# Splitting ScalarE's exponential and lower branch into two column parts in a graph attention kernel

**Profiler page.** How to read it: one execution, slowest core, us unless ns; L and a number is a source line. 1 busy time by engine, 2 the same in 40 slices (tenths; PEclk the granted TensorE clock), 3 DMA queues, 4 the chain that set the end, 5 groups by cost and what they waited for, 6 DMA issues and landing times.

```text
span 2131.3 us, 52400 instructions
## 1 busy us (share of the span) xinstructions
PE 1723.3 (81%) x15380; PEld 1487.6 (70%) x15380; DVE 1606.0 (75%) x3375; ACT 1289.5 (61%) x2335; POOL 1174.3 (55%) x1197
## 2 busy tenths in 40 slices
PE   5788887877787568888888888888888888888887
PEld 4577776776676457777777777777777777777764
DVE  6999997888787547777777766767777777777776
ACT  5156678777877446666666655656666666666651
POOL 4146777777671265555555556555555555556520
PEclk9999998999998779999999999999999999999999
DMA  4145678887882433333333333333333333333321
GB/s 115 39 100 123 138 142 153 159 150 148 147 157 66 134 108 108 109 109 108 109 107 108 109 105 106 109 107 106 108 109 109 108 108 108 109 110 110 109 57 31
DMA packets 142000, 237.54 MB, mean 111 GB/s; under 512 B 27997, under 2 KB 92849, under 8 KB 141914
## 3 DMA queue, kind: packets, MB, share of 16 engines
q0 software_dynamic: 49632, 143.79, 27.1%
q1 hardware_dynamic: 89128, 91.13, 17.8%
q10 hardware_dynamic: 3154, 1.60, 0.4%
HBM read 186.67 MB, written 10.68 MB: 93 GB/s over the span
## 4 chain that ended last, share of the span: by engine, by line
PE 52%; issue 9%; another core or an unknown queue 2%; ACT 1%; DVE 1%; DMA 0%; ACTq 0%; POOL 0%; POOLq 0%; DVEq 0%
PE ps L1300 11%; PE ps L1306 10%; PE ps L1301 10%; PE ps L1280 8%; PE psA L1318 5%; PE ps L1275 4%; PE ps L1285 2%; PE ps L1042 1%; PE ps L1053 0%; PE ps L1050 0%; PE psA L1061 0%; ACT h_hi L1352 0%; DVE x L1114 0%; DMA ga<-table_a,idx 0%
## 5 line engine op out<-in xcount | busy, mean ns | idle before, releaser
L1253 POOL DMA_INDIRECT ga<-table_a,idx x784 | 764.8, 976 | 542.2 <-PE ps L1306 236.5
L1356 ACT ACTIVATE h<-ps 128x512 bf16<-128x512 f32 x392 | 233.9, 597 | 474.2 <-PE ps L1306 342.5
L1300 PE MATMUL ps<-wm_hi,h_hi 128*128 128x256 f32 x1568 | 430.1, 303 | 87.4 <-issue 68.1
L1301 PE MATMUL ps<-wm_lo,h_hi 128*128 128x256 f32 x1568 | 404.9, 288 | 68.3 <-issue 67.7
L637 POOL DMA_INDIRECT head_n<-scr_eye,row_at x250 | 321.6, 1286 | 221.6 <-PE psC L683 100.3
L1427 DVE SCALAR_TENSOR_TENSOR rest<-ps,h 128x512 f32<-128x512 f32 x392 | 269.9, 691 | 218.9 <-ACT h L1356 202.1
L1300 PEld LDWEIGHTS ps<-wm_hi,h_hi 128*128 128x128 f32 x1568 | 301.7, 192 | 159.7 <-issue 120.5
L1301 PEld LDWEIGHTS ps<-wm_lo,h_hi 128*128 128x128 f32 x1568 | 302.3, 193 | 82.3 <-issue 81.9
L1306 PE MATMUL ps<-wm_hi,h_lo 128*128 128x256 f32 x1568 | 278.3, 287 | 38.9 <-issue 35.6
L1432 DVE TENSOR_TENSOR h<-rest,h 128x512 bf16<-128x512 f32 x392 | 269.4, 687 | 51.4 <-issue 29.9
L1421 DVE SCALAR_TENSOR_TENSOR h_lo<-ps,h_hi 128x512 fp32r<-128x512 f32 x392 | 264.6, 691 | 20.1 <-ACT h_hi L1352 13.3
(11 more groups left out here) (193 smaller groups left out, 2540.4 us busy)
## 6 DMA issues: line engine op xcount, KB each, us to landing
dstb<-scr_dst SPq DMA_DIRECT2D x196, 126.0 KB
cnt<-stage SPq DMA_DIRECT2D x125, 195.3 KB
cnt<-stage SPq DMA_DIRECT2D x125, 109.9 KB
ga<-table_a,idx POOLq DMA_INDIRECT x784
bw<-table_b SPq DMA_DIRECT2D x196, 63.0 KB
table_b<-cnt SPq DMA_DIRECT2D x12, 336.0 KB
head_n<-scr_eye,row_at POOLq DMA_INDIRECT x250
table_a<-pr SPq DMA_DIRECT2D x12, 224.0 KB
```

What stands on the lines that cost most here:

```text
L1253: pool.indirect_dma_start(ga[:, u, k, :], None, table_a, bass.IndirectOffsetOnAxis(ap=idx[:, u, k:k + 1], axis=0)).then_inc(gathered[u][k] ...
L1300: pe.matmul(ps2[q][:, t % 2, :], hi, w_hi[:, k, :], start=False, stop=True, skip_group_check=True)
L1301: pe.matmul(ps2[q][:, t % 2, :], hi, w_lo[:, k, :], start=False, stop=True, skip_group_check=True)
```

**Starting point.**

| what | value |
|---|---|
| measured time, median | 2126.95 us |
| profiled execution, its own time | 2133.09 us |
| its span | 2131.3 us |
| PE busy | 1723.3 us (81%) |
| DVE busy | 1606.0 us (75%) |
| ACT busy | 1289.5 us (61%) |
| POOL busy | 1174.3 us (55%) |
| L757 ACT, 128x626, one | 813 ns |
| L762 ACT, 128x626, one | 716 ns |
| L793 ACT, 126x626, one (and its accumulator read) | 687 ns (194 ns) |
| L768 ACT exponential, 125x3125, one | 2888 ns, x25 |
| L803 ACT lower branch, 125x3125, one | 2890 ns, x25 |
| L885 DVE weighting, 125x1875 and 125x1250, shortest and longest | 1445 and 2115 ns, x50 |
| L874 DVE leaky step, 125x1875 and 125x1250, shortest and longest | 1502 and 2199 ns, x50 |

**Reference program.**

```python
h = node_states @ kernel
edge_states = h[edges].reshape(edges.shape[0], 2 * units)
scores = jax.nn.leaky_relu(edge_states @ kernel_attention, negative_slope=0.2)[:, 0]
scores_exp = jnp.exp(jnp.clip(scores, -2.0, 2.0))
tgt = edges[:, 0]
denom = jax.ops.segment_sum(scores_exp, tgt, num_segments=n_nodes)
alpha = scores_exp / (denom[tgt] + EPS)
neigh = h[edges[:, 1]]
out = jax.ops.segment_sum(neigh * alpha[:, None], tgt, num_segments=n_nodes)
```

**Modification.** The exponential and the lower branch are each two instructions over the column parts 0 to 1874 and 1875 to 3124. The exponential's parts stand behind the copies at u = 0 and u = 1, those of the lower branch at u = 2 and u = 3. Both semaphores count two for a block, and VectorE waits for each part before it uses it.

```diff
--- before.py
+++ after.py
@@ -53,8 +53,8 @@
 WEIGH_AT = (2, 4)
 LEAKY_AT = (3, 4)
 SHIFT_AT = 2
-EXP_AT = 0
-LOW_AT = 1
+EXP_AT = (0, 1)
+LOW_AT = (2, 3)
 
 
 GT = 4
@@ -761,10 +761,10 @@
                 act.wait_ge(apart_ready, made + 1)
                 act.activation(third_n[:, w % HEADS, :], apart[:, :], ACT.Relu, bias=1.0, scale=-1.0).then_inc(third_ready, 1)
 
-            def exp(b):
-
-                slot = pr[:, (b + 1) % PR, :]
-                act.wait_ge(leaky_ready, (b + 1) * 2)
+            def exp(b, part):
+
+                slot = pr[:, (b + 1) % PR, slice(*PROB_CUTS[part])]
+                act.wait_ge(leaky_ready, b * 2 + part + 1)
                 act.activation(slot, slot, ACT.Exp, bias=centre[:, 0:1]).then_inc(exp_ready, 1)
 
             act.reg_load(regs[0:2], T.win_tab[0:1, 0:2])
@@ -780,7 +780,6 @@
             act.sem_inc(prob_ready, 4)
 
             def body(t, v):
-                slot = pr[:, (v + 2) % PR, :]
                 b = t * BPT + v + 1
 
                 made = (v + 1) * WPB + 2
@@ -793,16 +792,18 @@
                     act.activation(stage[0:WME, w % STAGES, 0:SWE].rearrange("p (k n) -> p k n", k=2), psC[w % 2][0:WME, :, 0:HALF], ACT.Copy,
                                    accum_out=T.edges_of[0:WME, bass.ds(t * (BPT * WPB) + w, 1)]).then_inc(bank_read, 1)
                     third_hot(w + 2, made + u)
-                    if u == EXP_AT and v >= 0:
-                        exp(v)
-                    if u == LOW_AT:
+                    if u in EXP_AT and v >= 0:
+                        exp(v, EXP_AT.index(u))
+                    if u in LOW_AT:
                         if v >= 0:
                             act.wait_ge(chunk_done, t * (2 * CH) + (v // 2) * CH + CH)
                         else:
                             act.wait_ge(centre_ready, 1)
-                        act.activation(slot, s1r[0:BLK, :], ACT.Relu, bias=T.s2_low[:, bass.ds(b, 1)], scale=SLOPE).then_inc(low_ready, 1)
+                        cols = slice(*PROB_CUTS[LOW_AT.index(u)])
+                        act.activation(pr[:, (v + 2) % PR, cols], s1r[0:BLK, cols], ACT.Relu, bias=T.s2_low[:, bass.ds(b, 1)], scale=SLOPE).then_inc(low_ready, 1)
             blocks(act, body)
-            exp(NBLK - 1)
+            for part in range(2):
+                exp(NBLK - 1, part)
             act.wait_ge(chunk_done, CH + TURNS_A * 2 * CH)
             act.wait_ge(spread_ready, 4)
             for m in range(WIN):
@@ -869,8 +870,7 @@
 
                 cols = slice(*PROB_CUTS[part])
                 slot = pr[:, (v + 2) % PR, cols]
-                if part == 0:
-                    dve.wait_ge(low_ready, t * BPT + v + 2)
+                dve.wait_ge(low_ready, (t * BPT + v + 1) * 2 + part + 1)
                 dve.scalar_tensor_tensor(slot, s1r[0:BLK, cols], T.s2_up[:, bass.ds(t * BPT + v + 1, 1)], slot, ALU.add, ALU.max).then_inc(leaky_ready, 1)
 
             def weigh(t, v, part):
@@ -881,7 +881,7 @@
                     for s in range(STAGES):
                         stored = ((t * BPT + v + 1) * WPB - 1 - s) // STAGES + 1
                         dve.wait_ge(stage_out[s], 32 * stored + 32)
-                    dve.wait_ge(exp_ready, t * BPT + v + 1)
+                dve.wait_ge(exp_ready, (t * BPT + v) * 2 + part + 1)
                 dve.scalar_tensor_tensor(slot, slot, CEIL, counts[0:BLK, v % 2, ks, 0:SW], ALU.min, ALU.mult).then_inc(prob_ready, 1)
 
             def shift_keys(v):
```

**Estimate beforehand.** VectorE was taken as almost always busy in attention. Per block, 1.1 us saved against 1.0 to 2.1 lost, partly hidden, gave net 0.3 us, times 25: 8 us slower, so 2135 us, range 2108 to 2162.

**Outcome.** Change in run time: +0.41%.

The changed kernel took 2141.39 us (median of 25 runs, 2136.60 to 2149.99), beside 2131.88 us (25 runs) for the kernel before: a ratio of 1.0041, 95% interval 1.0028 to 1.0054, slower by about 9 us. The ratios given here are not those of the two medians, from which they differ by up to 0.05% (in run 5 by 0.2%). The profiled execution took 2140.11 us, its span is 2138.4 us against 2131.3 before.

A forecast was written before the change was run, and what follows sets the result against it.

The forecast's parts named there:

- The early first part of the exponential saves 1.1 us a block: Attention, ahead of the weighting: 1875 columns are out 1.1 us sooner than the whole, at most about 27 us over 25 blocks.
- the strongest way to the other side: TensorE's backlog wholly hides the later lower branch and half of 27 us is saved: 2114 us; chance of faster 0.3.
- The lower part ends 1.0 to 2.1 us later: ScalarE, ahead of the leaky step: first lower part ends 1.0 us later, or 2.1 where TensorE's third window sets it.
- Net 0.3 us a block, 25 times: Attention: 1.1 us saved against 1.0 to 2.1 lost, partly hidden, over 25 blocks: 8 us slower.
- almost always busy: VectorE in attention, about 90 to 660 us: idle mainly ahead of the weighting, 42.2 + 14.6 us, and 5.7 before the leaky step.
- the mean that the prediction used: VectorE's idle time in attention, taken as some 2.3 us a block over 25 blocks.
- Partly hidden by TensorE's backlog: Attention: part of the 1.0 to 2.1 us lost is given back, as TensorE still has windows and chunk sums in hand.
- The extra instructions, 9 us of ScalarE's time: ScalarE: each second instruction costs about 0.17 us more, 9 us in all, partly in its idle time.

The follow-up runs named there:

- run 5: Kernel before with both operations split everywhere, the change's new places only in blocks below 8, old places later: 2145.57 us against 2136.00 us, ratio 1.0025.

**Why the kernel became slower, and where the prediction was right and wrong.**

**The main cause: the first part of the lower branch comes a window later, and VectorE waits for it.** With only the two lower-branch parts moved one window sooner, the changed kernel took 2133.88 us against 2135.57 us for the kernel before, so the loss of 0.41% was gone. With nothing but the whole lower branch moved one window later in the kernel before, the time rose by 1.56%, to 2168.00 us. After the change VectorE's leaky step begins 0.03 to 0.04 us behind the lower part in all 24 blocks, and its waiting rose from 6.1 to 50.2 us; that of the weighting fell from 64.3 to 28.2 us. The net, 8.0 us more waiting, is the measured loss of some 9 us but for 1 us.

**Direction and size: right.** A loss of 8 us was forecast (2135 from 2126.95 us), and about 9 was measured (2141.39 us, beside 2131.88 for the kernel before). The direction came out for the reason given: the later lower branch costs more than the early exponential saves. But two steps behind the number were wrong, and their errors cancelled; that it came out so close is luck.

**"The early first part of the exponential saves 1.1 us a block": wrong.** Its length was right, 1.85 us against 1.8 estimated. But the step took one block, in which the weighting began 0.13 us after the exponential, for all blocks. In the kernel before, the weighting began within 0.15 us of the exponential's end in 7 of 25 blocks only; in the first six it began 0.5 to 2.8 us later with no idle time at all, and in most others it waited on for the store of the counts, as the list of waits had said (42.2 us for the store, 14.6 for the exponential). With both operations split but left at their old places, the weighting still waited 61.0 us (64.3 before), and the time did not fall (ratio 1.0007, 0.9989 to 1.0025). That also decides the strongest way to the other side, a gain of 13 us: there was nothing measurable to gain at this wait, even with the lower branch in its old place.

**"The lower part ends 1.0 to 2.1 us later": right where it was looked at, too little elsewhere.** In the block that it was read from, the time from the start of the exponential to the end of the (first) lower part went from 7.7 to 9.1 us. As a mean of the last sixteen blocks it went from 8.2 to 9.1 us, but in the first eight from 7.8 to 10.7 us. There TensorE's third window ends late, with more edge tiles in each window: the trace of before has 550 of the edge-tile matmuls (L697) in the 202 us up to 322 us, and 457 in the 328 us behind. In the block at 210 us after the change, ScalarE stood idle 1.75 us before the copy ahead of the lower part, which began 0.03 us after TensorE's third window had ended.

**"Net 0.3 us a block, 25 times": the sum was right, its spread wrong.** In the traces the first eight blocks lost 1.3 us each (10.4 us from the first to the ninth weighting) and the other sixteen nothing (338.7 and 338.4 us; traces of kernels with the same places there differ by up to 4 us). The prediction called VectorE almost always busy. It was, in 198.6 of the 202 us up to 322 us, but only in 264.4 of the 328 us behind. The first eight have more edges: VectorE had 1.0 us of idle time in all ahead of the two steps there, so nearly every wait at the leaky step is time lost (11.0 us more idle, 10.4 us longer). Later, VectorE has some 4 us idle a block waiting for exponential and store; what it waits at the leaky step it no longer waits at the weighting (69.3 us before, 66.4 after, both steps together). The timed runs bear this out: with the new places only from block 8 on, the ratio was 0.9998 (0.9980 to 1.0016); with the new places only in the blocks before that, 1.0025 (1.0006 to 1.0044). The later blocks swallow only so much: with the whole lower branch a window later they took 11.5 us longer too, in its trace. The Trainium skill says in "Perfetto Trace Analysis", "Optimization Strategy", that kernels can have several regimes and that gaps are to be sought within the regime of interest. This case agrees, even inside one stage: the mean that the prediction used, 2.3 us idle a block, was some 4 us in the later blocks and almost none in the first eight.

**"Partly hidden by TensorE's backlog": the hiding is there, its cause was not shown.** The traces before and after, and the two kernels that had the new places in only one part of the blocks, show the late blocks absorbing the delay in the wait for store and exponential. That TensorE's work in hand is what absorbs it was argued and not tested.

**The extra instructions, 9 us of ScalarE's time "partly in its idle time": no cost was measured.** The split alone has a ratio of 1.0007 (0.9989 to 1.0025), whatever it costs and gains together, and the run with the lower branch one window sooner has all 50 extra instructions at a ratio of 0.9992. The two exponential parts back to back took 3.08 us where the whole took 2.89. The Trainium skill, "ScalarE: Activation LUTs", section "What ACT_TABLE_LOAD costs", gives about 280 ns and 0.833 ns a column for an instruction whose bias is read from a column in memory, and an overlap of about 93 ns between neighbours. By that rule, an estimate, the parts take 1.84 and 1.32 us, and 3.07 us as a pair; the traces agree with 1.85, 1.33 and 3.08.

**What the split of the lower branch did.** At the later place, the whole lower branch costs 1.56%, the split one 0.44% with the exponential whole and 0.41% with the exponential split too. So the change is a bad move of place, mostly repaired by the split of the lower branch; the split of the exponential, at these places, adds nothing measurable.

Open: why store and exponential together hold the weighting where they do in the later blocks. No run made the store earlier or shorter. There the DMA engines were busy 0.80 of the time (0.63 from 120 to 322 us), and TensorE waited 26.7 us for the gathered rows of `head_n` (1.9 us from 90 to 322 us), so the DMA engines may set the pace of these blocks; that was not tested.

**What to carry to other kernels.**

Before crediting an earlier producer, look in every block whether its consumer starts right behind it: a single block in which it does is no evidence, and a consumer that waits for two things gains nothing from the one that comes first. Idle time of the limiting engine can swallow a new wait only in the blocks that have idle time, and only so much of it, so take the stage apart where its load changes and price a move from the blocks with none. Splitting a long instruction where its consumer is split cost nothing measurable here, on an engine with idle time, but the first part is of use only if it isn't put later than the whole was.

**What the runs showed of the hardware.**

With both operations split at their old places, VectorE's wait for the store of a window's counts, 195.3 and 109.9 KB in two transfers, ended 9.2 us after the second was issued in one block, in a stretch (322 to 650 us of that run) where the 16 DMA engines were busy 0.82 of the time. The prediction had taken the exponential for the slower of the two. And after the change an idle gap that the view of waits put down to "issue" was, in 11 of 24 blocks, a plain wait for ScalarE: the timeline showed the start 0.03 to 0.04 us behind the end of the producer.
